# Decoder block on one core: key preparation at a later point, four PSUM banks for the score maxima, weighted sums in two parts

## The chip, the cores and the metric

The kernel runs on one NeuronCore of one Trainium2 chip. The metric is the device time of one execution, in microseconds (us).

## What is computed

A block of four layers over x (4 sequences of 256 tokens, width 256), each behind a layer norm and with a gate: a state-space layer on the context, a mixture of 8 experts in which all experts are computed, a cross attention with 32 heads of 8 numbers and rotated queries and keys, and a mixture of 8 experts with the best 2 of each token.

```python
x = x + tanh(g_xattn[0]) * state_space(ctx_1024, layernorm(x), ...)
x = x + tanh(g_ffn[0])   * ffn_0(layernorm(x), Wg, Wu, Wd, Wr, temperature)
x = x + tanh(g_xattn[1]) * attention(layernorm(x), ctx_1024, pos, pos, Wq, Wkv, Wout, bout)
x = x + tanh(g_ffn[1])   * ffn_1(layernorm(x), gate_w, gate_b, w1, b1, w2, b2)

# ffn_0: all 8 experts, F = 256
weights = golden_weights(x, Wr, temperature)     # sigmoid of the router, a zone, the best two as a fallback
h = silu(einsum('btd,edf->betf', x, Wg)) * einsum('btd,edf->betf', x, Wu)
out = einsum('bte,betd->btd', weights, einsum('betf,efd->betd', h, Wd))

# attention: 32 heads of 8
q = apply_axial_rope((x @ Wq).reshape(b, n, 32, 8), pos)
k, v = split(ctx @ Wkv); k = apply_axial_rope(k.reshape(b, 256, 32, 8), pos)
w = softmax(einsum('bqhd,bkhd->bhqk', q, k) / sqrt(8))
out = einsum('bhqk,bkhd->bqhd', w, v).reshape(b, n, 256) @ Wout + bout
```

## The kernel before

Each engine has a program written out by hand (`@block.sync`, `@block.vector` and so on, from L1702); semaphores order them. TensorE is PE, VectorE is DVE, ScalarE is ACT, GpSimd is POOL. PSUM is one tensor `ps` of 8 banks, 128 x 512 floats each.

**First expert layer.** After the state-space layer PE projects keys and values (`kv_pe`, L867, L873) and ACT copies them out (L896, L899). DVE normalises x: POOL computes `rstd` (L184), DVE scales eight tiles (`ln_scale`, L179), PE transposes (L192), ACT copies (L200). PE makes the router's logits (`gate0_pe`, L557). ACT splits the transposed x and the first expert's weights into a high part (L622, L633), takes the tanh (table load L565, L569); DVE subtracts for the low parts (`split_x_dve` L627, `low_dve` L638). DVE also writes `before_all`, eight copies of a constant (L583), which `top2` multiplies with (L531); then comes the router's chain (L588 to L596, `top2` L528 to L535), the first expert's hidden values (`hidden0`, L766), and the rest of the router (L600 to L614). `moe0_pe` issues, per half of an expert's tokens ("turn"), 24 products for gate and up (`up`, L712) and 24 for down (`down`, L724). `up` waits for the low part of the weights (L638), `down` for those of the hidden values and of the down weights (`down_parts_dve`, L673 and L668). The semaphore `M["dn"]` counts `down`s, and starts at 2.

**Keys.** `keys_pool` (L930) runs on POOL after the `rstd` of the second layer norm: constants (L934 to L938), per half of the heads two products and a sum over 128 x 1024 (L943, L944, L946), and eight masked copies of the keys, `km` (L950). It waits for the end of the state-space layer (`S["yT"]`, L933). Attention needs its results.

**Attention.** 8 units (a batch entry and half of the heads), 4 steps each: `STEPS` = 32. `att_pe` (L981) has:
- `A(s, r)` (L999): scores with queries in rows, for the maxima. It goes into a ring of banks 4 to 6 (`ring_bank`, L978); DVE reduces each to its maxima (`head_max`, L1173), and so frees the bank. The ring also takes the transposed maxima (`max_rows` L1009, read at L1191) once per unit, and the transposed outputs (`outputs` L1057, read at L1203 and L1207).
- `B(s, half, scores)`: two scores with keys in rows (L1023), between them and the last part the `A`s of step s + 5, then two products that subtract the maxima ("picks", L1030). Scores use banks 0 to 3 in pairs; ACT takes the exponential of a pair (L1132).
- `PV(g)` (L1046): the weighted sums of a step, over both key chunks (`kc`), in bank 7; ACT copies them out (`rows_out_act`, L1148).

A row group holds 32 of PE's rows: the two scores of a `B` and two `A`s use four different ones. The last five steps have no `A`. `ring_places` (L962) gives each user of the ring its number.

Of the kernel before, what the change touches and what calls it, by code (L numbers as in the profile page):

```python
# [7 lines left out]
ALU = mybir.AluOpType  # L8
# [6 lines left out]
P = 128  # L15
# [5 lines left out]
EXPERTS = 8  # L21
# [45 lines left out]
def program(nc, a, out):  # L67
    ctx = ExitStack()
    with ctx:
# [435 lines left out]
        before_all = sb("before_all", [P, NT, EXPERTS * EXPERTS])  # L505
# [14 lines left out]
        def top2(dve, score, mask):  # L520
# [10 lines left out]
            then(dve, v.tensor_tensor(pair_eq[:, :, :], pair_eq[:, :, :], before_all[:, :, :], ALU.mult))  # L531
# [43 lines left out]
        def gate0_dve(dve):  # L575
# [6 lines left out]
            for t in range(NT):  # L582
                link(v.tensor_copy(before_all[:, t, :], before[:, :, :].rearrange("p e j -> p (e j)")))  # L583
# [346 lines left out]
        def keys_pool(pool):  # L930
            g = nc.gpsimd
            pool.wait_ge(T["marks"], 16)
            pool.wait_ge(S["yT"], BATCH)  # L933
# [43 lines left out]

        def ring_bank(n):  # L978
            return 4 + n % 3

        def att_pe(pe):  # L981
# [9 lines left out]
            def A(s, r):  # L991
# [4 lines left out]
                if n >= 3:  # L996
                    pe.wait_ge(T["ring"], n - 2)
# [5 lines left out]
            def max_rows(U):  # L1003
# [3 lines left out]
                pe.wait_ge(T["ring"], n - 2)  # L1007
# [5 lines left out]
            def B(s, half, scores):  # L1013
# [3 lines left out]
                p = 2 * s + half  # L1017
                if p >= 2:
                    pe.wait_ge(T["exp"], p - 1)
                k0 = b * SEQ + kc * P  # L1020
                for i in range(2):
                    r = 2 * (1 - half) + i
                    nc.tensor.matmul(ps[:, 2 * (p % 2) + i, :], group(kT, r)[:, un, k0:k0 + P],  # L1023
# [4 lines left out]
                for i in range(2):  # L1028
                    r = 2 * (1 - half) + i
                    mm = nc.tensor.matmul(ps[:, 2 * (p % 2) + i, :], group(pick, r)[:, jp, :],  # L1030
                                          group(mT, r)[:, U % 2, :, :].rearrange("p j q -> p (j q)"),
                                          start=False, stop=True, skip_group_check=True)
                mm.then_inc(T["B"], 1)

            def PV(g):
# [7 lines left out]
                for kc in range(2):  # L1043
                    for r in range(4):
                        head = 16 * un + 4 * r + 2 * jp + jj
                        mm = nc.tensor.matmul(ps[32 * r:32 * r + HD + 1, 7, 0:256], v9[:, 2 * b + kc, head, :],  # L1046
                                              probs[:, o % 2, kc, 1 - r // 2, r % 2, jj, :], start=(kc == 0), stop=(kc == 1),
                                              skip_group_check=True)
# [756 lines left out]
```

## Time and profile before

| | us |
|---|---|
| median of 3 runs | 829.92 (828.96 to 831.23) |
| the profiled execution's own time | 827.53 |
| its span | 825.7 |
| PE busy | 658.9 (80%) |
| DVE busy | 534.1 (65%) |
| ACT busy | 344.5 (42%) |
| POOL busy | 166.5 (20%) |
| mean granted clock of PE, of full speed | 0.901 |

Busy time counts when an engine has an instruction in work; matmuls are pipelined. The chain that ended last is followed back from the last instruction, and names what each step waited for: PE 65%, DVE 17%, POOL 4% of the span. A row of the timeline gives start, duration, engine, line, operation, output and input, and a count where instructions of one kind are merged; in brackets the idle time before it and what ended that. A float product on PE is recorded as two instructions.

### The profile page before, as it was taken

The page shows a single profiled execution, that of the slowest core. Times are in us where ns is not written, and L with a number is a line of the kernel's source. Part 1 is how long each engine was busy: PE and PEld are TensorE (multiplying, and loading weights), DVE is VectorE, ACT ScalarE, POOL GpSimd, SP SyncE. Part 2 cuts the span into 40 slices and gives each one's busy share as a digit, 9 for nine tenths or more (in the row PEclk, how much of TensorE's full clock was granted, in tenths as well). Part 3 has the DMA queues.
Part 4 walks back from the last instruction along what each step waited for, and adds up shares of the span by engine and source line. Part 5 has one row for each costly group of instructions (what it writes and reads, how often), then busy time and mean ns, then how long its engine had stood idle before and what let it go on. Part 6 is the DMA issues. An engine that isn't in the chain of part 4 may idle for free.

```text
span 825.7 us, 10446 instructions
## 1 busy us (share of the span) xinstructions
PE 658.9 (80%) x3440; PEld 430.7 (52%) x3441; DVE 534.1 (65%) x918; ACT 344.5 (42%) x458; POOL 166.5 (20%) x116
## 2 busy tenths in 40 slices
PE   1443766668589999976889999998725999999983
PEld 1111222224568888873344444434524888888872
DVE  3479999996985566645656767642464665556634
ACT  1244544455333333323325444454104556655630
POOL 0710655554910000000000000000002322222200
PEclk9965999999589999988759999999756999999996
DMA  4100000002001121002000000001803911111004
GB/s 92 38 0 0 0 0 0 0 0 77 25 1 39 42 72 38 13 0 102 0 1 1 1 2 1 2 1 57 310 0 117 327 60 38 35 35 38 26 19 159
DMA packets 32186, 36.59 MB, mean 44 GB/s; under 512 B 6761, under 2 KB 28508, under 8 KB 32156
## 3 DMA queue, kind: packets, MB, share of 16 engines
q1 hardware_dynamic: 29948, 30.16, 11.3%
q0 software_dynamic: 2208, 6.03, 2.3%
q8 instruction: 18, 0.29, 0.1%
q14 instruction: 12, 0.10, 0.0%
HBM read 31.08 MB, written 5.11 MB: 44 GB/s over the span
## 4 chain that ended last, share of the span: by engine, by line
PE 65%; DVE 17%; issue 8%; POOL 4%; DMA 2%; ACT 2%; SPq 1%; DVEq 0%; POOLq 0%; ACTq 0%
PE ps L712 10%; PE ps L1559 10%; PE ps L1544 8%; PE ps L1023 7%; PE ps L724 6%; PE ps L999 5%; DVE arena_high L323 5%; PE ps L1046 4%; POOL arena_high L442 3%; PE ps L1553 2%; PE ps L987 2%; DMA posT<-in_fside_BxSx 2%; DVE arena L271 2%; DVE xn L179 2%; PE ps L1057 1%
## 5 line engine op out<-in xcount | busy, mean ns | idle before, releaser
L1173 DVE TENSOR_REDUCE arena<-ps 128x2 f32<-128x512 f32 x128 | 82.5, 686 | 47.8 <-PE ps L999 47.7
L712 PE MATMUL ps<-xr,gu_r 128*128 128x512 f32 x384 | 95.0, 405 | 7.2 <-DVE gu_r L638 3.9
L999 PE MATMUL ps<-arena 32*128 32x512 f32 x256 | 97.5, 706 | 3.2 <-DVE arena L1173 3.2
L1132 ACT ACTIVATE arena_high<-ps 128x1024 f32<-128x1024 f32 x64 | 65.5, 1023 | 82.8 <-PE ps L1030 79.5
L1649 DVE TENSOR_TENSOR up_r<-arena,up_r 128x1024 fp32r<-128x1024 f32 x46 | 56.2, 1224 | 65.2 <-ACT up_r L1601 65.2
L1559 PE MATMUL ps<-arena,arena_high 128*128 x368 | 85.0, 385 | 2.3 <-ACT arena_high L1611 2.3
L184 POOL TENSOR_TENSOR rstd<-vareps,minushalf 128x8 f32<-128x8 f32 x4 | 8.5, 2133 | 387.5 <-DVE vareps L174 387.5
L712 PEld LDWEIGHTS ps<-xr,gu_r 128*128 128x128 f32 x384 | 74.0, 196 | 23.2 <-DVE gu_r L638 4.0
L389 PE MATMUL ps<-arena_high,ident 128*128 128x512 f32 x128 | 61.9, 606 | 24.9 <-POOL arena_high L442 24.9
L1023 PE MATMUL ps<-arena 32*128 32x512 f32 x256 | 77.8, 671 | 0.5 <-DVE arena L1191 0.5
L1559 PEld LDWEIGHTS ps<-arena,arena_high 128*128 128x128 f32 x368 | 69.4, 193 | 11.3 <-issue 2.5
L442 POOL TENSOR_TENSOR arena_high<-arena_high,arena 128x1024 f32<-128x1024 f32 x32 | 63.9, 1998 | 50.0 <-DVE arena_high L323 39.0
L1544 PE MATMUL ps<-up_r,xt_r 128*128 128x512 f32 x276 | 71.3, 408 | 3.0 <-DVE xt_r L1652 3.0
L1544 PEld LDWEIGHTS ps<-up_r,xt_r 128*128 128x128 f32 x276 | 51.7, 194 | 14.1 <-DVE up_r L1649 2.3
L1601 ACT CAST up_r<-arena 128x1024 fp32r x46 | 48.3, 1052 | 15.0 <-DVEq L1447 15.0
L724 PE MATMUL ps<-d_r,h_r 128*128 128x256 f32 x384 | 50.9, 291 | 4.3 <-DVE h_r L673 4.3
L1611 ACT ACTIVATE arena_high<-arena_high 128x512 f32<-128x512 f32 x46 | 28.3, 633 | 61.6 <-DVE arena_high L1663 61.6
L724 PEld LDWEIGHTS ps<-d_r,h_r 128*128 128x128 f32 x384 | 50.3, 199 | 5.8 <-DVE h_r L673 4.5
L389 PEld LDWEIGHTS ps<-arena_high,ident 128*128 128x128 f32 x128 | 22.9, 189 | 51.6 <-POOL arena_high L442 34.0
L750 ACT ACTIVATE arena<-ps 128x512 f32<-128x512 f32 x32 | 19.1, 598 | 63.3 <-PE ps L712 63.3
L999 PEld LDWEIGHTS ps<-arena 32*128 32x128 f32 x256 | 33.6, 201 | 22.6 <-DVE arena L1173 19.4
L766 DVE TENSOR_TENSOR arena<-arena,ps 128x512 f32<-128x512 f32 x32 | 21.8, 685 | 32.5 <-ACT arena L750 32.5
(282 smaller groups left out, 1067.4 us busy)
## 6 DMA issues: line engine op xcount, KB each, us to landing
arena<-in_L_ffn_w SPq DMA_DIRECT2D x16, 1024.0 KB, 7.9
arena<-in_L_ffn_Wg SPq DMA_DIRECT2D x8, 256.0 KB, 2.9
arena<-in_L_ffn_Wu SPq DMA_DIRECT2D x8, 256.0 KB, 3.5
arena<-in_L_ffn_Wd SPq DMA_DIRECT2D x8, 256.0 KB, 2.7
X<-in_x SPq DMA_DIRECT2D x1, 1024.0 KB, 6.3
xn_d<-xn SPq DMA_DIRECT2D x1, 1024.0 KB, 4.9
xn<-y_d SPq DMA_DIRECT2D x2, 512.0 KB, 4.4
xnT<-y_d SPq DMA_DIRECT2D x2, 512.0 KB, 6.6
```

Of the source, the lines that this page charges most:

```text
L389: mm = nc.tensor.matmul(ps[:, 4 + 2 * e + th, :], ident[:, :], hC[:, e, th * 512:(th + 1) * 512], start=False, stop=False, skip_group_chec ...
L442: nc.gpsimd.tensor_tensor(hC[:, e, :], h[:, e, :], c_sb[:, s, :], ALU.mult).then_inc(S[f"hC{e}"], 1)
L712: mm = nc.tensor.matmul(ps[:, 2 * f + g, :], gu_r[:, slot, wp, g, c, f * P:(f + 1) * P], xr[:, xp, c, th * 512:(th + 1) * 512], start=(c = ...
L724: mm = nc.tensor.matmul(ps[:, 4 + 2 * th + t // 2, (t % 2) * 256:(t % 2) * 256 + 256], h_r[:, th, hp, f, t * P:(t + 1) * P], d_r[:, wp, f, :],
L999: nc.tensor.matmul(ps[:, ring_bank(n), :], group(qT, r)[:, un, q0:q0 + P], group(km, r)[:, un, b, 2 * jp:2 * jp + 2, :].rearrange("p j k - ...
L1023: nc.tensor.matmul(ps[:, 2 * (p % 2) + i, :], group(kT, r)[:, un, k0:k0 + P], group(qm, r)[:, un, b, 2 * jp:2 * jp + 2, :].rearrange("p j ...
L1132: nc.scalar.activation(probs[:, o % 2, kc, half, :, :, :].rearrange("p r j q -> p (r j q)"), ps[:, 2 * (p % 2):2 * (p % 2) + 2, :].rearran ...
L1173: v.tensor_reduce(out, ps[:, ring_bank(n), :].rearrange("p (j k) -> p j k", j=2), AX.X, ALU.max, negate=True).then_inc(T["ring"], 1)
L1544: mm = nc.tensor.matmul(ps[:, half, :], xt_r[:, x, c, :], up_r[:, w, c, half * 512:(half + 1) * 512], start=(k == 0), stop=(k == len(parts ...
L1559: mm = nc.tensor.matmul(ps[:, 4, 0:DM], h1[:, f, :], w_sb[:, bass.ds(e, 1), 1, f * DM:(f + 1) * DM].rearrange("p o n -> p (o n)"), start=( ...
L1601: nc.scalar.copy(up_r[:, 0, :, half * 512:(half + 1) * 512], up_weights(e, half)).then_inc(M["w_hi"], 1)
L1649: v.tensor_tensor(up_r[:, 1, :, at], up_weights(e, half), up_r[:, 0, :, at].bitcast(F32), ALU.subtract).then_inc(M["w_lo"], 1)
```

## The change

Three edits:
1. `before_all` and its eight copies go; `top2` reads `before` with a repeated index.
2. `keys_pool` waits for `M["dn"]` to reach 3, so for the first `down`, and no longer for the end of the state-space layer.
3. The ring has four banks, 4, 5, 6 and 0. Scores have three, 1 to 3, each alone: each pick signals, each exponential takes one bank of 512, and a score waits for the exponential three before it. `PV` is split by key chunk: chunk 1 of step s - 2 behind the first `B` of a step, chunk 0 of step s - 1 behind the second and the outputs. The copy out (`rows_out_act`) stands between the second and third exponential of a step. The fourth `A` waits until DVE has read bank 0.

```diff
@@ top2, gate0_dve
-        before_all = sb("before_all", [P, NT, EXPERTS * EXPERTS])
-            then(dve, v.tensor_tensor(pair_eq[:, :, :], pair_eq[:, :, :], before_all[:, :, :], ALU.mult))
+            lower_no = before[:, :, :].rearrange("p e j -> p (e j)").unsqueeze(1).to_broadcast([P, NT, EXPERTS * EXPERTS])
+            then(dve, v.tensor_tensor(pair_eq[:, :, :], pair_eq[:, :, :], lower_no, ALU.mult))
...
-            for t in range(NT):
-                link(v.tensor_copy(before_all[:, t, :], before[:, :, :].rearrange("p e j -> p (e j)")))
@@ keys_pool
-            pool.wait_ge(S["yT"], BATCH)
+            pool.wait_ge(M["dn"], 3)
@@ ring and scores
+        RING = (4, 5, 6, 0)
-            return 4 + n % 3
+            return RING[n % len(RING)]
+        def ring_free(n):
+            return n - len(RING) + 1
+        def score_bank(m):
+            return 1 + m % 3
@@ A, max_rows, outputs
-                if n >= 3:
-                    pe.wait_ge(T["ring"], n - 2)
+                if n == 3:
+                    pe.wait_ge(T["rope"], 10)
+                if ring_free(n) > 0:
+                    pe.wait_ge(T["ring"], ring_free(n))
@@ B
-                p = 2 * s + half
-                if p >= 2:
-                    pe.wait_ge(T["exp"], p - 1)
                 for i in range(2):
-                    r = 2 * (1 - half) + i
-                    nc.tensor.matmul(ps[:, 2 * (p % 2) + i, :], group(kT, r)[:, un, k0:k0 + P],
+                    r, m = 2 * (1 - half) + i, 4 * s + 2 * half + i
+                    if m >= 3:
+                        pe.wait_ge(T["exp"], m - 2)
+                    nc.tensor.matmul(ps[:, score_bank(m), :], group(kT, r)[:, un, k0:k0 + P],
...
-                mm.then_inc(T["B"], 1)
+                                     start=False, stop=True, skip_group_check=True).then_inc(T["B"], 1)
@@ PV
-            def PV(g):
+            def PV(g, kc):
-                pe.wait_ge(T["exp"], 4 * o + 4)
-                if g:
+                pe.wait_ge(T["exp"], 8 * o + 4 * kc + 4)
+                if g and kc == 0:
                     pe.wait_ge(T["o"], g)
@@ the loop over steps
                 B(s, 0, early)
                 if s >= 2:
-                    PV(s - 2)
+                    PV(s - 2, 1)
                 if s % 4 == 3 and U + 1 < UNITS:
                     max_rows(U + 1)
                 B(s, 1, late)
                 if s >= 3:
                     outputs(s - 3)
+                if s >= 1:
+                    PV(s - 1, 0)
@@ att_act
-                for half in range(2):
-                    p = 2 * s + half
-                    act.wait_ge(T["B"], p + 1)
+                for k in range(4):
+                    m = 4 * s + k
+                    if k == 2 and s >= 2:
+                        rows_out_act(act, s - 2)
+                    act.wait_ge(T["B"], m + 1)
```

The program of PE in a middle step of attention, before:

```order
L1023 MATMUL ps<-arena 128x512 x2
L999 MATMUL ps<-arena 128x512 x2
L1030 MATMUL ps<-arena 128x512 x2
L1046 MATMUL ps<-arena_high,arena 9x256 x8
L1023 MATMUL ps<-arena 128x512 x2
L999 MATMUL ps<-arena 128x512 x2
L1030 MATMUL ps<-arena 128x512 x2
L1057 MATMUL ps<-ident,arena 128x128 x2
```

And the same step with the change (L1031 are the scores, L1008 the `A`s, L1038 the picks, L1052 the weighted sums, L1064 the outputs):

```order
L1031 MATMUL ps<-arena 128x512 x2
L1008 MATMUL ps<-arena 128x512 x2
L1038 MATMUL ps<-arena 128x512 x2
L1052 MATMUL ps<-arena_high,arena 9x256 x4
L1031 MATMUL ps<-arena 128x512 x2
L1008 MATMUL ps<-arena 128x512 x2
L1038 MATMUL ps<-arena 128x512 x2
L1064 MATMUL ps<-ident,arena 128x128 x2
L1052 MATMUL ps<-arena_high,arena 9x256 x4
```

Half of the eight weighted sums moved behind the outputs; nothing else moved.

The program of POOL where the keys are prepared, with the semaphores that each instruction waits for, before:

```order
L184 TENSOR_TENSOR rstd<-vareps,minushalf 128x8 [waits ln_var]
L934 MEMSET arena 128x1024 [waits ssm_yT,att_marks]
L935 CAST arena<-ident 128x128
L937 CAST arena<-marks 128x128 x2
L938 MEMSET arena 128x256
L943 TENSOR_TENSOR arena<-arena 128x1024 [waits att_raw,att_sin]
```

and with the change:

```order
L184 TENSOR_TENSOR rstd<-vareps,minushalf 128x8 [waits ln_var]
L932 MEMSET arena 128x1024 [waits moe0_dn,att_marks]
L933 CAST arena<-ident 128x128
L935 CAST arena<-marks 128x128 x2
L936 MEMSET arena 128x256
L941 TENSOR_TENSOR arena<-arena 128x1024 [waits att_raw,att_sin]
```

The order is the same; the whole preparation stands behind a later signal, of PE's first `down`.

## Rows read from the trace of the kernel before

**Rows 1.** Timeline, normalisation, router and first expert: start us, us, engine, line, operation.
```profile
201.52 9.75 DVE L179 TENSOR_SCALAR xn<-X,meanvar,rstd 128x256 f32<-128x256 f32 x8 [1.78 <-POOL rstd L184]
203.87 2.49 POOL L943 TENSOR_TENSOR arena<-arena 128x1024 f32<-128x1024 f32 x1
205.56 1.08 ACT L200 COPY xnT<-ps 128x512 f32<-128x512 f32 x2
...
211.45 8.05 DVE L583 COPY before_all<-before 128x64 f32<-128x64 f32 x8
...
213.81 2.00 ACT L622 CAST xr<-xnT 128x1024 fp32r<-128x1024 f32 x2
...
216.77 1.28 ACT L565 ACT_TABLE_LOAD   x1
...
223.78 8.38 PE L712 MATMUL ps<-xr,gu_r 128*128 128x512 f32 x24 [3.86 <-DVE gu_r L638]
...
242.66 3.03 PE L724 MATMUL ps<-d_r,h_r 128*128 128x256 f32 x24
```
**Rows 2.** Timeline, like work elsewhere, where POOL is idle.
```profile
378.34 2.67 DVE L179 TENSOR_SCALAR xn<-X,meanvar,rstd 128x256 f32<-128x256 f32 x8 [1.77 <-POOL rstd L184]
...
605.47 0.23 DVE L528 TENSOR_TENSOR pair_gt<-arena_high 128x64 f32<-128x64 f32 x1
...
609.93 0.19 DVE L535 TENSOR_SCALAR arena_high<-rank 128x64 bf16<-128x64 f32 x1
```
**Rows 3.** One line's instructions: duration ns min/median/max, first and last start.
```profile
L638 DVE TENSOR_TENSOR gu_r<-arena,gu_r x8: 1216/1218/2050, 221.7 to 344.6; 128x1024 fp32r<-128x1024 f32 x8
```
```profile
L950 POOL TENSOR_SCALAR arena<-arena,marks x8: 1111/1120/3216, 218.3 to 229.1; 128x1024 f32<-128x1024 f32 x8
```
**Rows 4.** Chain that ended last, in the expert stage: start us, us, what.
```profile
259.56 2.87 PE ps L724 x24
262.43 5.50 PE ps L712 x24
```
**Rows 5.** Timeline, one middle step of attention.
```profile
483.60 0.70 PE L1023 MATMUL ps<-arena 32*128 32x512 f32 x2
...
484.79 1.29 DVE L1173 TENSOR_REDUCE arena<-ps 128x2 f32<-128x512 f32 x2 [1.37 <-PE ps L999]
484.87 0.20 PEld L1057 LDWEIGHTS ps<-ident,arena 128*128 128x128 f32 x2 [0.64 <-issue]
...
484.98 1.02 ACT L1132 ACTIVATE arena_high<-ps 128x1024 f32<-128x1024 f32 x1 [1.19 <-PE ps L1030]
485.24 0.70 PE L1023 MATMUL ps<-arena 32*128 32x512 f32 x2
...
486.07 0.76 PE L999 MATMUL ps<-arena 32*128 32x512 f32 x2
...
487.19 1.05 PE L1046 MATMUL ps<-arena_high,arena 128*9 128x256 f32 x16
488.17 0.70 PE L1023 MATMUL ps<-arena 32*128 32x512 f32 x2
```
**Rows 6.** Timeline: transposed maxima, and the start of two late steps without `A`.
```profile
474.14 0.40 PE L1009 MATMUL ps<-arena 128*128 128x128 bf16 x4
...
552.11 1.13 PE L1023 MATMUL ps<-arena 32*128 32x512 f32 x4
...
556.00 1.13 PE L1023 MATMUL ps<-arena 32*128 32x512 f32 x4
```
**Rows 7.** Costliest groups on the page: an activation of 128 x 512 from PSUM.
```profile
L750 ACT ACTIVATE arena<-ps 128x512 f32<-128x512 f32 x32 | 19.1, 598 | 63.3 <-PE ps L712 63.3
```
**Rows 8.** Timeline: the fourth `A`, and the first `B`.
```profile
395.71 1.16 PE L999 MATMUL ps<-arena 32*128 32x512 f32 x2 [1.05 <-DVE arena L1173]
...
416.70 1.22 PE L1023 MATMUL ps<-arena 32*128 32x512 f32 x2 [0.52 <-DVE arena L1191]
```
**Rows 9.** Windows: length, then busy us and count of PE, PEld, DVE, ACT, POOL, clock, DMA.
```profile
412.00:440.00 28.00, 25.79 (x143) 11.79 (x142) 17.15 (x36) 8.65 (x10) 0.00 (x0) 0.66 0.00 1
```

More of the change, by code:

```diff
@@ L1006, in max_rows @@
                 pe.wait_ge(T["mp"], U + 2)
-                pe.wait_ge(T["ring"], n - 2)
+                pe.wait_ge(T["ring"], ring_free(n))
                 for k in range(4):
@@ L1028, in B @@
                 for i in range(2):
[L1029 to L1032, printed above, removed]
-                mm.then_inc(T["B"], 1)
-            def PV(g):
+                    r, m = 2 * (1 - half) + i, 4 * s + 2 * half + i
+                    nc.tensor.matmul(ps[:, score_bank(m), :], group(pick, r)[:, jp, :],
+                                     group(mT, r)[:, U % 2, :, :].rearrange("p j q -> p (j q)"),
+                                     start=False, stop=True, skip_group_check=True).then_inc(T["B"], 1)
+            def PV(g, kc):
                 o, jj = g // 2, g % 2
@@ L1039, in PV @@
                 b, un = U // 2, U % 2
-                pe.wait_ge(T["exp"], 4 * o + 4)
-                if g:
+                pe.wait_ge(T["exp"], 8 * o + 4 * kc + 4)
+                if g and kc == 0:
                     pe.wait_ge(T["o"], g)
[L1043 to L1048, printed above, removed]
-                mm.then_inc(T["pv"], 1)
+                for r in range(4):
+                    head = 16 * un + 4 * r + 2 * jp + jj
+                    mm = nc.tensor.matmul(ps[32 * r:32 * r + HD + 1, 7, 0:256], v9[:, 2 * b + kc, head, :],
+                                          probs[:, o % 2, kc, 1 - r // 2, r % 2, jj, :], start=(kc == 0), stop=(kc == 1),
+                                          skip_group_check=True)
+                if kc == 1:
+                    mm.then_inc(T["pv"], 1)
             def outputs(g):
@@ L1054, in outputs @@
                 pe.wait_ge(T["o"], g + 1)
-                pe.wait_ge(T["ring"], n - 2)
+                pe.wait_ge(T["ring"], ring_free(n))
                 for qt in range(2):
@@ L1090, in att_pe @@
                     outputs(s - 3)
-            for g in range(STEPS - 2, STEPS):
-                PV(g)
-                outputs(g - 1)
+                if s >= 1:
+                    PV(s - 1, 0)
+            PV(STEPS - 2, 1)
+            PV(STEPS - 1, 0)
+            outputs(STEPS - 3)
+            PV(STEPS - 1, 1)
+            outputs(STEPS - 2)
             outputs(STEPS - 1)
```

10 lines of the change are left out of this document (4 added, 6 removed).

## The prediction

> **What bounds the kernel now.** I read the timeline around each edit first, then the same operation where nothing stands beside it, then the chain that ended last. Two stretches matter.
>
> *Between the second layer norm and the first expert DVE is held up.* The eight scalings of x take 9.75 us there [rows 1]; at the next layer norm the same eight take 2.67 us [rows 2]. The eight copies into `before_all` take 8.05 us [rows 1], each only 64 numbers wide. What differs is POOL: it runs key preparation all the time (a product of 2.49 us stands right beside the scalings) [rows 1]. The split at L638 took 2.05 us once and 1.22 us in the median; a masked copy on POOL took 1.11 us in the median and 3.22 us once [rows 3]. So the two engines lock each other out for the length of an instruction, either way round. PE waits for this: its first expert product starts at 223.78 us [rows 1].
>
> *In attention PE is the bound, but not without pauses.* A middle step lasts 488.17 - 483.60 = 4.57 us [rows 5]. The second `B` of a step takes 484.87 - 483.60 = 1.27 us, the outputs 0.37, the first `B` of the next step 487.19 - 485.24 = 1.95, the weighted sums 0.98 [rows 5]. The two `B`s hold the same work. In the slower one, an `A` starts only at 486.07, when DVE has ended the two reductions that began at 484.79 and took 1.29 (L1173 to 486.08) [rows 5]: with three banks, that `A` needs the bank of the second reduction. That is a pause of 0.68 us. Late steps without `A` take 556.00 - 552.11 = 3.89 us [rows 6], which is 4.57 - 0.68: PE's own work.
>
> About 0.3% (2.5 us) is what a measurement of this kernel can tell from no change.
>
> **The change, part by part.**
>
> *1. before_all.* The copies take 8.05 us with POOL beside them. Once POOL is quiet DVE would have waited for ACT's split anyhow (below), so the removal is worth nothing on top of edit 2. The repeated index leaves L531 a product over 512 floats: 0.
>
> *2. Keys later, the gain.* DVE's scalings end at 201.52 + 2.67 = 204.2 us. PE can transpose the second half at once behind the first; ACT copies the first two pieces at 205.56 in 1.08 us [rows 1], so all four end at about 207.7. Then ACT's own work is the path: two splits 2.00, the weights' split and the table load (from 213.81 to 216.77 + 1.28 = 4.24 us in all) [rows 1], then the tanh of some 0.35: 207.7 + 4.6 = 212.3 us. DVE's low parts end beside that. PE starts its products at 212.4 and not 223.78: 11.4 us earlier. They take 8.38 us [rows 1], as the clock will be low after the same kind of gap: to 220.8. DVE's chain from tanh to the first hidden values is free of POOL. `top2` uncontended takes 609.93 + 0.19 - 605.47 = 4.65 us [rows 2], the operations ahead of it about 2.5: ready at 219.6, before PE is. The next 24 products need at least 5.50 us [rows 4], and the rest of the router and three splits on DVE follow the last hidden value: `down` starts at about 227.6 and not 242.66 [rows 1]. **Gain 15.0 us.** Bounds: 13 (logits of the router at a low clock, tanh later) to 16.5.
>
> *2b. Keys later, the price.* POOL now runs beside the expert stage: about 2.4 us of constants, six products of up to 2.49 and eight masked copies of 1.11 [rows 1, 3], some 26 us, from 231 to 257. Attention needs them 130 us later: no wait there. Behind POOL's wait stands only the `rstd` of the third layer norm, which is due later still. Beside it DVE has splits with both inputs in SBUF. Per turn of 5.50 + 2.87 = 8.37 us [rows 4] PE has no pause, so what counts is slack. The splits of hidden values have some 2 us of it. L638, once in two turns, has almost none (it ends some 0.4 us before PE starts at 262.43 [rows 4]). In 26 us it stands there once or twice. The longest wait is one POOL product, 2.49 - 0.4 = 2.1 us. I take **1.5 us**; ends 0 (POOL happens to wait instead, as in the 3.22 us row [rows 3]) and 4.2 (twice the longest).
>
> [...]
>
> *3. Four banks in the ring.* An `A` now needs the bank freed four earlier: in the pause above that is the first of the two reductions, done at 484.79 + 0.65 = 485.4, before the `A` can start. So the 0.68 us go. DVE has four reductions of 0.65 and 0.5 of outputs in a step, about 3.3 us with gaps: under PE's 3.9. Next is late:
>
> *3b. Three banks for scores.* The second score of a `B` waits for the first exponential of the `B` before. Count from the start of a step: outcome of the first `B` reaches ACT at 484.98 - 483.60 = 1.38 us [rows 5]; an exponential of 512 takes about 0.60 [rows 7]; so it is free at 2.0. PE starts the second `B` at 1.27 + 0.49 (half of the weighted sums) = 1.76, and its second score is due about 0.1 later: a new pause of about 0.2 us. For the `B` after, the outputs and the other half of the sums lie between (0.86 us): no pause. The step is 1.27 + 0.49 + 1.27 + 0.2 + 0.37 + 0.49 = **4.1 us**, 0.45 less than now. ACT has 4 x 0.60 + 0.37 = 2.8 us in it. Bounds per step: 0 (the exponentials cost as much as the ring did) to 0.68 (no pause).
>
> *3c. Sum over steps.* At full clock there are 22 steps with `A`. In 17 the gain is 0.45: 7.6 us. In five the transposed maxima (some 0.35 us, L1009 at 474.14 [rows 6]) lie between the `B`s and hide the exponential, but DVE has 1.2 us more to do there and runs late: 0.5 each, 2.5 us. The last five steps have no `A` and no pause now, and get the one of 0.2: -0.9. At the end half of the last sums is done earlier: +0.3. **9.5 us.**
>
> *3d. Before that.* The fourth `A` starts at 395.71, when the first reduction is done [rows 8]; now when bank 0 has been read, 0.6 us sooner. Over the twelve next, three banks leave DVE idle whenever PE's latency is longer than the reductions, worst at the low clock; a fourth bank takes away about 1.4 us of it. The first five steps run largely at the low clock (0.66 granted on average from 412 to 440 us [rows 9]), where PE's own work is the longer: about 2.4 us in all. **4.4 us**; ends 1 and 10, the latter if fuller work brings the clock back sooner.
>
> **Sum.** 15.0 - 1.5 + 9.5 + 4.4 = 27.4 us. The profiled execution (827.53) would become 800.1; the median shown is 2.4 us above it, so against 829.92 the forecast is **802.5 us**.
>
> **Rivals.**
> - *The exponentials take the place of the ring.* If the score released by the first exponential is late by 0.68 and not 0.2, no steady step gains. For it: three banks are one less than now, each exponential has its fixed part (0.60 for half of the elements that take 1.02 [rows 5, 7]), and the slack is only 0.1 to 0.2. Against: the row of 1.38 us and the half of the sums in between. 802.5 + 10 = 812.5. Chance 0.14.
> - *The clock comes back earlier.* The stretch from 412 to 440 has 0.66 [rows 9] and with four banks PE pauses less. Half of its 28 us at 0.66 regained is some 6 us: 796.5. Chance 0.18.
> - *POOL's lock costs the expert stage more*, every split held and the delays adding up past the slack: the 4.2 us, and 2 more: 807. Chance 0.07.
> - *It does not do what it says:* DVE is slow between 201 and 224 for another reason than POOL, and only `before_all` goes: 829.9 - 8 - 14 = 808. The locked pairs of rows speak against. Chance 0.02.
> - *Slower: the clock stays low in attention.* PE bounds a step with 3.9 us of work at full clock; at half, 7.8. The place is the middle of attention, where the clock is full now. Each step lost costs 3.9 us, so beyond 27.4 / 3.9 = 7 of 32 steps the kernel is slower; with ten, 841. For it: the clock is low early in attention, when PE pauses for the ring [rows 9]. Against: pauses get shorter, from 0.68 to 0.2. Chance 0.02. [...]
>
> **How the numbers follow.** The forecast has 0.57. The bounds of its terms, not all at one end, give 794 to 811. With the rivals at 796.5, 807, 808 and 812.5 the range of 8 in 10 is 794 to 813. Only the last rival is slower; no change needs all losses at once. Faster 0.97, within 0.3% 0.01, slower 0.02.
>
> **What would show it.** Right: the eight scalings near 2.7 us; first expert product about 11 us and first `down` about 15 us earlier; POOL's keys beside the expert stage, with one or two L638 of over 1.3 us; a middle step of 4.1 us, in which no PE wait ends on a reduction and a short one ends on an exponential; late steps of 4.1 us, longer than the 3.89 now. Wrong: a middle step near 4.57 us, a clock under full after 450 us, or a turn of the expert stage much over 8.37 us after POOL is done.

## The result, and the profile after

| | before | changed |
|---|---|---|
| median, us | 829.44 (828.63 to 831.23, 4 runs) | 803.92 (803.6 to 812.12, 4 runs) |
| ratio | | 0.9713 (95% interval 0.965 to 0.9777) |
| span of the profiled execution | 825.7 | 802.3 |
| mean granted clock | 0.901 | 0.914 |
| DVE busy | 534.1 | 519.3 |

Timed twice more beside the kernel before, the changed kernel took 808.86 us against 828.3 (ratio 0.978, 0.9708 to 0.9852), and 809.44 against 827.6 (0.9755, 0.9713 to 0.9796). Its 14 single times lie in two clusters, seven from 802.7 to 804.7 and seven from 809.0 to 815.8; the two profiled executions "changed" and "changed, again" below are of the first, "changed, third" is the slowest of the second. So the change is worth 18 to 25 us (medians timed together), and a single execution can be 10 us off.

The span in stages, each measured between the starts of two instructions in the timeline. "norm 2, 3, 4" is POOL's `rstd` (L184) of the second, third and fourth layer norm. The e-rows are the experiments further down.

| kernel | start of norm 2 | to first `down` | to norm 3 | to first `B` | to norm 4 | to the end | span |
|---|---|---|---|---|---|---|---|
| before | 199.81 | 42.85 | 133.99 | 40.05 | 172.17 | 236.83 | 825.7 |
| changed | 201.24 | 26.87 | 137.56 | 37.10 | 166.71 | 232.82 | 802.3 |
| changed, again | 201.52 | 26.91 | 137.66 | 37.15 | 166.70 | 232.66 | 802.6 |
| changed, third | 204.98 | 28.96 | 138.16 | 37.44 | 168.38 | 235.76 | 813.7 |
| e1 keys later | 204.63 | 28.91 | 138.20 | 39.80 | 173.29 | 233.17 | 818.0 |
| e2 no copies | 199.37 | 43.05 | 134.04 | 40.03 | 172.13 | 235.68 | 824.3 |
| e3 attention | 199.90 | 42.91 | 134.02 | 36.04 | 167.84 | 232.79 | 813.5 |
| e4 whole sums | 201.75 | 26.91 | 137.63 | 37.10 | 170.32 | 232.79 | 806.5 |
| e5 gated keys | 201.67 | 26.91 | 133.76 | 37.38 | 168.34 | 235.34 | 803.4 |
| e6 old banks | 199.94 | 26.91 | 137.60 | 41.19 | 163.00 | 235.76 | 804.4 |
| e7 ring of three | 199.17 | 26.91 | 137.60 | 41.20 | 175.05 | 235.47 | 815.4 |
| e11 four ahead | 202.36 | 28.95 | 134.03 | 36.07 | 165.83 | 232.36 | 799.6 |
| e12 ungated | 200.71 | 26.90 | 137.56 | 37.04 | 163.08 | 232.81 | 798.1 |

Before against changed, the stages differ by +1.43 - 15.98 + 3.57 - 2.95 - 5.46 - 4.01 us, which is -23.4, the difference of the spans. The third execution of the changed kernel shows how far the same program moves by itself: 3.7 us more ahead of norm 2, 2.1 up to the first `down`, 1.7 behind the first `B`, 2.9 behind norm 4.

*Up to the first `down`* (timeline, answers to [rows 1]):

```profile
202.95 2.67 DVE L179 TENSOR_SCALAR xn<-X,meanvar,rstd 128x256 f32<-128x256 f32 x8 [1.79 <-POOL rstd L184]
...
213.33 0.31 ACT L569 ACTIVATE arena<-ps,halfrt 128x64 f32<-128x64 f32 x1 [0.16 <-PE ps L557]
...
213.94 7.21 PE L710 MATMUL ps<-xr,gu_r 128*128 128x512 f32 x24 [0.71 <-ACT arena L569]
...
220.88 0.69 DVE L764 TENSOR_TENSOR arena<-arena,ps 128x512 f32<-128x512 f32 x1
...
221.62 5.73 PE L710 MATMUL ps<-xr,gu_r 128*128 128x512 f32 x24 [0.47 <-DVE arena L764]
...
228.11 3.13 PE L722 MATMUL ps<-d_r,h_r 128*128 128x256 f32 x24 [0.76 <-DVE h_r L671]
```

The scalings take 2.67 us, the first products start 0.61 us behind the start of tanh (L569), `top2` is done with the first hidden value right behind it at 220.88, and the second products (L710 at 221.62) have only 0.47 us of idle time before them.

*The keys beside the expert stage* (timeline, 240 to 249 us):

```profile
241.35 2.41 POOL L941 TENSOR_TENSOR arena<-arena 128x1024 f32<-128x1024 f32 x1
241.42 2.89 DVE L666 TENSOR_TENSOR d_r<-arena,d_r 128x512 fp32r<-128x512 f32 x1
...
243.71 2.82 POOL L942 TENSOR_TENSOR arena<-arena 128x1024 f32<-128x1024 f32 x1
244.24 3.38 DVE L671 TENSOR_TENSOR h_r<-arena,h_r 128x1024 fp32r<-128x1024 f32 x1
...
246.62 3.24 POOL L944 TENSOR_TENSOR arena<-arena 128x1024 f32<-128x1024 f32 x1
...
248.74 2.21 DVE L636 TENSOR_TENSOR gu_r<-arena,gu_r 128x1024 fp32r<-128x1024 f32 x1
```

This is what one engine holding up the other looks like. L666 starts 0.07 us behind POOL's L941 and ends at 244.31, 0.55 behind that product's end at 243.76: it waited for all of it, 2.89 us in place of the 0.68 of its line's median. L671 starts at 244.24, has POOL's next product in front of it, and takes 3.38 in place of 1.22. Both in a row make `down` at 247.76 wait 2.66 us, where before the change PE waited nowhere in this stage but ahead of the last `down`. That pause costs a second time (timeline of PE, and a window as explained below, 0.50 being the clock):

```profile
247.76 4.62 PE L722 MATMUL ps<-d_r,h_r 128*128 128x256 f32 x24 [2.66 <-DVE h_r L671]
252.22 5.63 PE L710 MATMUL ps<-xr,gu_r 128*128 128x512 f32 x24
```
```profile
248.00:251.00 3.00, 3.00 (x15) 3.00 (x15) 2.94 (x3) 1.05 (x1) 3.00 (x2) 0.50 0.00 0
```

From this `down` to the next products are 252.22 - 247.76 = 4.46 us, where a turn elsewhere has 2.87: 1.6 us more, with PE's clock at 0.50 right behind the pause. All eight profiled executions whose keys are prepared here without gates have this pause (2.63 to 2.67 us) and a dip behind it, to a mean of 0.50 to 0.61 over 3 us; in the other five the clock is 1.00 from 240 to 268 us. Counted from the first `down`, this `down` is 2.9 us later than before the change, the next products 4.5; 0.9 comes back behind the last `down` (not followed further), which leaves the 3.57 of the table.

*A middle step* (timeline, answers to [rows 5]; L1031 scores, L1052 sums, L1064 outputs):

```profile
452.75 0.70 PE L1031 MATMUL ps<-arena 32*128 32x512 f32 x2
...
454.02 0.62 PE L1052 MATMUL ps<-arena_high,arena 128*9 128x256 f32 x8
454.18 1.09 ACT L1145 ACTIVATE arena_high<-ps 128x512 f32<-128x512 f32 x2 [1.28 <-PE ps L1038]
...
454.57 0.95 PE L1031 MATMUL ps<-arena 32*128 32x512 f32 x2
...
456.10 0.44 PE L1064 MATMUL ps<-ident,arena 128*128 128x128 f32 x2
...
456.46 0.62 PE L1052 MATMUL ps<-arena_high,arena 128*9 128x256 f32 x8
...
457.01 0.70 PE L1031 MATMUL ps<-arena 32*128 32x512 f32 x2
```

The step lasts 457.01 - 452.75 = 4.26 us. The first `B` takes 1.27, half of the sums 0.55, the second `B` 456.10 - 454.57 = 1.53, outputs 0.36, the other half of the sums 0.55. The second `B` is 0.26 longer than the first: its second score needs the bank of the exponential that began at 454.18 and takes 0.59, so until 454.77.

*Late steps*, without `A` (timeline, answers to [rows 6]), 4.27 us and not 3.89:

```profile
538.49 1.13 PE L1031 MATMUL ps<-arena 32*128 32x512 f32 x4
...
542.76 1.13 PE L1031 MATMUL ps<-arena 32*128 32x512 f32 x4
```

*Ahead of the first `B` and behind it* (timeline of PE; answers to [rows 8]; L1018 are the transposed maxima, a mark in every fourth step):

```profile
385.20 1.12 PE L1008 MATMUL ps<-arena 32*128 32x512 f32 x2 [0.45 <-DVE arena L1177]
386.25 3.70 PE L994 MATMUL ps<-xnT,arena 128*128 128x512 f32 x8
...
401.64 0.61 PE L1018 MATMUL ps<-arena 128*128 128x128 bf16 x4 [1.68 <-DVE arena L1197]
402.77 1.22 PE L1031 MATMUL ps<-arena 32*128 32x512 f32 x2 [0.52 <-DVE arena L1202]
...
424.25 0.40 PE L1018 MATMUL ps<-arena 128*128 128x128 bf16 x4
...
441.69 0.40 PE L1018 MATMUL ps<-arena 128*128 128x128 bf16 x4
```

and the same marks before the change:

```profile
415.57 0.61 PE L1009 MATMUL ps<-arena 128*128 128x128 bf16 x4 [1.67 <-DVE arena L1186]
...
436.92 0.40 PE L1009 MATMUL ps<-arena 128*128 128x128 bf16 x4
...
455.53 0.40 PE L1009 MATMUL ps<-arena 128*128 128x128 bf16 x4
```

From the first mark to the second are 22.61 us, before 21.35; from the second to the third 17.44, before 18.61 (then 17.15 each time against 18.61).

*Windows* (length, busy of PE, PEld, DVE, ACT, POOL, clock, DMA; answers to [rows 9]):

```profile
402.00:412.00 10.00, 8.66 (x33) 2.96 (x30) 4.23 (x7) 1.50 (x3) 0.00 (x0) 0.50 0.00 0
412.00:420.00 8.00, 7.76 (x40) 2.50 (x44) 4.24 (x8) 2.96 (x7) 0.00 (x0) 0.59 0.01 2
420.00:424.00 4.00, 4.00 (x44) 1.50 (x36) 3.15 (x9) 2.60 (x6) 0.00 (x0) 1.00 0.00 0
432.00:540.00 108.00, 108.00 (x962) 39.32 (x954) 73.30 (x194) 60.96 (x126) 0.00 (x0) 1.00 0.01 1
```

The clock is 0.50 up to about 418.6 us, 16.9 us behind the first mark (before 15.2), and 1.00 from 420 through the rest of attention, although PE waits 0.26 us in a middle step.

### The profile page after: what moved, and what is told of

Same layout as the page of the kernel before. It is cut to its first block, busy times and chain, and to the rows that moved or that the text cites. A ratio compares the mean times of both kernels' runs of the same rounds, so it can differ in the third digit from the quotient of the medians.

```text
span 802.3 us, 10474 instructions
## 1 busy us (share of the span) xinstructions
PE 642.8 (80%) x3440; PEld 413.0 (51%) x3441; DVE 519.3 (65%) x910; ACT 348.4 (43%) x522; POOL 167.2 (21%) x116
## 4 chain that ended last, share of the span: by engine, by line
PE 67%; DVE 15%; issue 6%; POOL 4%; ACT 3%; DMA 2%; SPq 1%; DVEq 0%; POOLq 0%; ACTq 0%
PE ps L1570 10%; PE ps L710 10%; PE ps L1031 9%; PE ps L1555 8%; PE ps L722 6%; DVE arena_high L323 5%; PE ps L1052 4%; POOL arena_high L442 4%; PE ps L1564 2%; DMA posT<-in_fside_BxSx 2%; PE ps L1038 2%; PE ps L994 2%; DVE arena L271 2%; PE ps L1064 1%; PE ps L1008 1%
## 5 line engine op out<-in xcount | busy, mean ns | idle before, releaser
L1145 ACT ACTIVATE arena_high<-ps 128x512 f32<-128x512 f32 x128 | 69.5, 594 | 71.7 <-PE ps L1038 69.9
L710 PE MATMUL ps<-xr,gu_r 128*128 128x512 f32 x384 | 92.2, 396 | 1.2 <-ACT arena L569 0.7
L1031 PE MATMUL ps<-arena 32*128 32x512 f32 x256 | 86.3, 669 | 1.6 <-ACT arena_high L1145 1.1
L1008 PE MATMUL ps<-arena 32*128 32x512 f32 x256 | 78.7, 700 | 2.6 <-DVE arena L1184 2.2
L710 PEld LDWEIGHTS ps<-xr,gu_r 128*128 128x128 f32 x384 | 72.1, 191 | 16.4 <-DVE arena L764 0.9
L184 POOL TENSOR_TENSOR rstd<-vareps,minushalf 128x8 f32<-128x8 f32 x4 | 8.5, 2133 | 338.1 <-DVE vareps L174 338.1
L1555 PEld LDWEIGHTS ps<-up_r,xt_r 128*128 128x128 f32 x276 | 51.6, 194 | 13.9 <-DVE up_r L1660 2.3
L1031 PEld LDWEIGHTS ps<-arena 32*128 32x128 f32 x256 | 27.8, 191 | 29.9 <-ACT arena_high L1145 14.5
L774 DVE SCALAR_TENSOR_TENSOR X<-ps,comb,X 128x256 f32<-128x256 f32 x64 | 26.6, 477 | 24.1 <-PE ps L722 24.1
```

What stands on the lines that cost most here:

```text
L710: mm = nc.tensor.matmul(ps[:, 2 * f + g, :], gu_r[:, slot, wp, g, c, f * P:(f + 1) * P], xr[:, xp, c, th * 512:(th + 1) * 512], start=(c = ...
L1008: nc.tensor.matmul(ps[:, ring_bank(n), :], group(qT, r)[:, un, q0:q0 + P], group(km, r)[:, un, b, 2 * jp:2 * jp + 2, :].rearrange("p j k - ...
L1031: nc.tensor.matmul(ps[:, score_bank(m), :], group(kT, r)[:, un, k0:k0 + P], group(qm, r)[:, un, b, 2 * jp:2 * jp + 2, :].rearrange("p j q ...
L1145: nc.scalar.activation(probs[:, o % 2, kc, k // 2, k % 2, :, :].rearrange("p j q -> p (j q)"), ps[:, score_bank(m), :], ACT.Exp, scale=flo ...
L1555: mm = nc.tensor.matmul(ps[:, half, :], xt_r[:, x, c, :], up_r[:, w, c, half * 512:(half + 1) * 512], start=(k == 0), stop=(k == len(parts ...
```

## The experiments

**Edits 1 and 2 apart.** e1 is the kernel before with `pool.wait_ge(M["dn"], 3)`, e2 the kernel before without `before_all`.

> The kernel before with edit 2 alone: the key preparation waits for the first down, before_all and the attention stay as before. Theory (DVE and POOL held each other up between the second layer norm and the first expert): the first down comes some 15 to 16 us earlier although the eight copies into before_all are still there (they now take some 0.2 us each, 2 us and not 8), and the expert stage from first down to the third layer norm's rstd gets about 3.6 us longer: 829.5 - 16 + 3.6 = 817 us, 815 to 819. Rival (the copies themselves cost the 8 us): the copies still take near 8 us and the kernel ends near 825 us.

Measured: 816.68 us against 826.96, ratio 0.9858 (0.982 to 0.9896). The eight copies take 0.90 us in all and not 8.05, and the first `down` comes 28.91 us behind norm 2 and not 42.85. POOL was what held DVE; the rival falls. The sizes were somewhat off: 13.9 us earlier and not 15 to 16, and a price of 4.2 us and not 3.6. The 2.0 us to the changed kernel's 26.87 are not to be put down to edit 1: its third execution has no copies either and takes 28.96, with the same first products (8.36 us in both, 7.21 in the row above).

> The kernel before with edit 1 alone: the eight copies into before_all are gone, the key preparation stays where it was. Theory (ACT's splits and the tanh are next, so the copies are worth little): the first down comes 3 to 4 us earlier at most, the total is 825.5 to 827 us. Rival (DVE's copies are on the path as long as they last): the first down comes 8 us earlier, total 821.5 us. If edit 1 is worth nothing on top of edit 2, as the prediction had it, the gain here and the gain of edit 2 alone add up to more than both together bring.

Measured: 827.27 against 826.96, ratio 1.0009 (0.9992 to 1.0027): nothing, less than either theory said. The first products do start 2.4 us earlier behind norm 2 (21.56 against 23.97), but the first `down` does not (43.05 against 42.85). The timeline says why:

```profile
214.44 5.29 DVE L625 TENSOR_TENSOR xr<-xnT,xr 128x1024 fp32r<-128x1024 f32 x2 [3.37 <-ACT xr L620]
...
218.65 10.90 POOL L948 TENSOR_SCALAR arena<-arena,marks 128x1024 f32<-128x1024 f32 x8
...
220.80 1.04 DVE L586 TENSOR_SCALAR arena<-arena 128x64 f32<-128x64 f32 x1
...
220.93 8.02 PE L710 MATMUL ps<-xr,gu_r 128*128 128x512 f32 x24 [1.45 <-DVE gu_r L636]
...
221.87 1.08 DVE L587 TENSOR_SCALAR arena<-arena 128x64 f32<-128x64 f32 x1
```

DVE's low parts of x now take 5.29 us, where they took 2.35, and eight small operations of the router 0.8 to 1.1 each, two more than before (0.20 when alone). POOL has the same work to do, and other operations of DVE now stand beside it and are held. From the first products to the second are 13.63 us (220.93 to 234.56) and not 11.71, and the second ones run longer at the low clock (8.02 us, before 7.33; 0.50 in their first 3.4 us, before 0.61): 1.9 and 0.7 us given back, of 2.4 gained.

**Edit 3 alone.** e3 is the changed kernel with edits 1 and 2 undone.

> The kernel before with edit 3 alone: ring of four banks, scores alone in three banks, weighted sums in two parts; before_all and the early keys stay. Theory (what the two traces show from the third layer norm to the end of attention is the edit's: 3.0 us before the first B and 5.5 us behind it): total 829.5 - 8.5 = 821 us if the 4.0 us that the changed kernel gained behind attention are chance, 817 us if they belong to this edit. A middle step takes 4.26 us and a late one 4.27. Rival (part of the attention's gain came from the earlier stages, by way of the clock): less than 8.5, 823 to 825 us, with middle steps of 4.26 us all the same.

Measured: 816.21 against 826.96, ratio 0.9876 (0.9847 to 0.9905). From norm 3 to norm 4 it gains 212.22 - 203.88 = 8.3 us, as in the changed kernel (8.4), with the same steps, so this gain is the edit's and owes nothing to the earlier stages. 4.0 us more come behind attention, as there; but e1, without this edit, has 3.7 of them, so they do not belong to edit 3.

**What the price of the later keys is.** e5:

```diff
             for un in range(2):
+                pool.wait_ge(M["x_lo"], X_SPLITS + 3 * un + 3)
                 ra, rb = raw ...
...
+                pool.wait_ge(M["x_lo"], X_SPLITS + 3 * un + 9)
                 for j in range(4):
```

> The changed kernel, in which POOL's products and masked copies of the keys wait for chosen points of DVE's work in the expert stage (counted low parts of x and of the expert's weights), so that they fall into DVE's gaps. Theory (the price of the later keys, 3.6 us from first down to the third layer norm's input, is DVE's splits held by POOL's products): that stretch takes 134.0 us as before the change and not 137.6, and the total falls 3 to 3.5 us below the changed kernel's. Rival (the price has another cause, such as the clock or ACT's order): the stretch stays at 137.6 us and the total stays the same.

Measured: 804.67 (single times from 794.80 to 805.86) beside 808.86 of the changed kernel. The stretch takes 133.76 us and not 137.66: the price is gone to the last tenth, the clock's fall behind the pause with it (1.00 throughout from the first `down` to 350 us). The line of L671 (ns min/median/max), in the changed kernel and in this one:

```profile
L671 DVE TENSOR_TENSOR h_r<-arena,h_r x16: 1207/1217/3382, 226.8 to 355.8; 128x1024 fp32r<-128x1024 f32 x16
```
```profile
L671 DVE TENSOR_TENSOR h_r<-arena,h_r x16: 1208/1215/1220, 227.2 to 352.0; 128x1024 fp32r<-128x1024 f32 x16
```

That cause is shown. By time alone this run does not show it: its profiled execution lost 1.6 us in the first four steps of attention (24.25 us between the first marks) and 2.7 behind attention, where the router's logits ran at a clock of 0.50 (7.00 us). Not every line of DVE is held: in the changed kernel L764 and L774, which read one input from `ps`, keep their 0.69 and 0.48 us beside POOL's products (at most 0.689 in all 32 and 0.485 in all 64), where L666 and L671 took the 2.89 and 3.38 us above.

**What in edit 3 gives the steps their gain.** e4 has the sums whole, behind the first `B`; e7 has `RING = (4, 5, 6)`; e6 has edits 1 and 2, the old banks, and of edit 3 only the following, with the copy out between the two exponentials of a step (its counts and the last steps follow from this):

```diff
-                    PV(s - 2)
+                    PV(s - 2, 1)
...
+                if s >= 1:
+                    PV(s - 1, 0)
```

> The changed kernel with the weighted sums whole again, 16 matmuls behind the first B of a step; ring of four and three score banks stay. Theory (a middle step is PE's own work and a short wait for an exponential): splitting costs 0.12 us per step (0.55 twice and not 0.98 once), and whole sums ahead of the second B cover its wait for the exponential, while a wait of 0.2 to 0.3 us moves to the first B of the next step, which has only the outputs (0.37) ahead: step 1.27 + 0.98 + 1.27 + 0.37 + 0.3 = 4.19 us, total some 2 us under the changed kernel, 801 to 803 us. Rival (the split between both gaps is what keeps the wait short): the wait in front of the first B grows to 0.5 us or more, a step takes 4.4 us, and the total is 807 us or more.

Measured: 810.22, ratio 0.9793 (0.9739 to 0.9847), beside 0.9713 to 0.978 of the changed kernel. A step takes 4.27 us, the wait for the exponential is 0.37 (the first `B` has 452.32 - 450.68 = 1.64 for 1.27). The step came between the two expectations (4.19 and 4.4). The total lies where the rival had it, but the two intervals overlap, so by time alone e4 is not told from the changed kernel. By the stages the split brings a middle step nothing, a step with transposed maxima 0.25 (4.60 against 4.35), and the first four steps 2.1 us (24.76 between the first marks against 22.61, with the clock at 0.50 up to 20.5 us behind the first mark and not 16.9).

> The kernel before with edits 1 and 2 and with the weighted sums in two parts (and the copy out between a step's two exponentials), but with the old banks: a ring of three, scores in four banks and pairs. Theory (what the old step waited 0.68 us for is DVE's second reduction, and half of the sums put between the two Bs on either side gives it the time): step 4.3 us as with the change, transposed maxima 17.2 to 17.4 us apart, total within 2 us of the changed kernel. Rival (only the fourth bank takes that wait away): step 4.57 us as before plus 0.12 for the split, maxima 18.6 us or more apart, total 8 us above the changed kernel.

Measured: 806.15 (ratio 0.975, 0.97 to 0.98) against 808.86 of the changed kernel. The theory holds, and more than it said; a middle step (timeline; L1021 scores, L1043 sums, L1055 outputs) lasts 4.13 us:

```profile
452.99 0.70 PE L1021 MATMUL ps<-arena 32*128 32x512 f32 x2
...
454.38 0.62 PE L1043 MATMUL ps<-arena_high,arena 128*9 128x256 f32 x8
...
454.93 0.70 PE L1021 MATMUL ps<-arena 32*128 32x512 f32 x2
...
456.21 0.44 PE L1055 MATMUL ps<-ident,arena 128*128 128x128 f32 x2
...
456.57 0.62 PE L1043 MATMUL ps<-arena_high,arena 128*9 128x256 f32 x8
...
457.12 0.70 PE L1021 MATMUL ps<-arena 32*128 32x512 f32 x2
```

The ring costs 0.12 (first `B` 1.39), the exponential nothing. So with the sums in two parts neither a fourth bank nor single scores are needed: the marks are 17.13 us apart, as with the change (17.15). From norm 3 to norm 4 it takes 204.19, the changed kernel 203.81, but otherwise spread: 4.1 us more ahead of the first `B`, 3.7 less behind it (2.4 of these in the first four steps, where its clock of 0.50 ends 13 us behind the first mark and not 16.9).

> The changed kernel with a ring of three banks (bank 0 unused), single score banks and split sums kept. Theory (the fourth bank is worth little once the sums are split, and the wait for the exponential is there anyway): step 4.3 to 4.5 us, total 0 to 6 us above the changed kernel; the prologue loses the 3.0 us that the fourth bank gave there. Rival (the fourth bank is what gives the step its gain): the 0.68 us come back, step 4.9 us, total 15 us above.

Measured: 816.99, ratio 0.9859 (0.9838 to 0.9881), 8 us above the changed kernel's median, between the two expectations (12.8 by the profiled executions). A step takes 4.42 us, as the theory had it: both waits, 0.11 for the ring and 0.3 for the exponential. Ahead of the first `B` it lost 4.1 us, not 3.0, and from there to norm 4 8.4, of which 3.8 lie in the first four steps. The clock stays low longest here, at 0.50 up to 23 us behind the first mark (26.45 us between the first marks).

**What the fourth bank does ahead of the first `B`.** e12 is e6 with four banks for the first 16 `A`s alone; e11 has the gates of e5 as well.

```diff
-            return 4 + n % 3
+            return (4, 5, 6, 0)[n % 4] if n < 16 else 4 + n % 3
...
-                if n >= 3:
-                    pe.wait_ge(T["ring"], n - 2)
+                if n == 3:
+                    pe.wait_ge(T["rope"], 10)
+                if n >= 4:
+                    pe.wait_ge(T["ring"], n - 3 if n < 16 else n - 2)
```

> The kernel before with edits 1 and 2, POOL's keys gated into DVE's gaps, the weighted sums in two parts, the old banks (ring of three, scores in four banks and pairs), and a fourth bank in the ring only for the 16 As ahead of the first B. Theory (the split gives the steps their gain, the fourth bank is worth some 4 us ahead of the first B and nothing behind it, the lock costs 3.8 us): from the third layer norm's rstd to the first B 37.2 us and not 41.2, from first B to the fourth layer norm's rstd some 163 us, from first down to the third layer norm 133.8: a span of 797 us if the stretch behind attention takes 235.5 and 794 if it takes 232.7, so some 7 us under the changed kernel in the same call. Rival (the four banks ahead only bring the clock's return at another point, and give back behind the first B what they gain ahead of it, as 37.1 + 166.7 against 41.2 + 163.0 could be read): 166 us and more behind the first B, span 800 or more, within 3 us of the changed kernel.

> The same without the gates on POOL. Theory (the stages add up): 3.8 us more from first down to the third layer norm's rstd (137.6), the rest as in the kernel beside it, total 3 to 4 us above it, and 3 to 4 us below the changed kernel. Rival (the fourth bank ahead of the first B is worth nothing in sum): the same time as the changed kernel, with over 166 us behind the first B.

> The changed kernel beside these two, for its own spread. Theory (its executions differ by the clock in short stretches behind the expert stage and behind attention, by 2 to 4 us each): single times between 802 and 815 us, median 804 to 809, some 20 to 25 us under the kernel before. If the profiled run has 232.7 us behind attention a third time, that stretch goes with this kernel and is no chance.

Measured: e11 795.94 (ratio 0.9623, 0.9586 to 0.9659), e12 799.79 (0.967, 0.9633 to 0.9707), the changed kernel 809.44 (0.9755). e11 beats both kernels, and e12 by what the gates are worth (3.85, expected 3 to 4). Both gain more on the changed kernel's median than expected, 13.5 and 9.7 us for 7 and 3 to 4; against the lower half of that kernel's times (802.7 to 804.7) they gain 7 to 9 and 3 to 5. Between e6 and e12 the program differs ahead of the first `B` only. Timeline of PE there, e6 and then e12:

```profile
384.61 1.12 PE L997 MATMUL ps<-arena 32*128 32x512 f32 x2 [1.05 <-DVE arena L1175]
385.66 5.40 PE L985 MATMUL ps<-xnT,arena 128*128 128x512 f32 x8
390.99 1.13 PE L997 MATMUL ps<-arena 32*128 32x512 f32 x6
...
404.52 0.61 PE L1007 MATMUL ps<-arena 128*128 128x128 bf16 x4 [1.68 <-DVE arena L1188]
```

```profile
384.66 1.12 PE L999 MATMUL ps<-arena 32*128 32x512 f32 x2 [0.44 <-DVE arena L1170]
385.71 3.70 PE L985 MATMUL ps<-xnT,arena 128*128 128x512 f32 x8
389.34 1.14 PE L999 MATMUL ps<-arena 32*128 32x512 f32 x8
...
401.09 0.61 PE L1009 MATMUL ps<-arena 128*128 128x128 bf16 x4 [1.68 <-DVE arena L1190]
```

From norm 3 (364.45 in e6, 365.17 in e12) the fourth `A` comes 0.67 us earlier. The last projection takes 3.70 us and not 5.40, and the clock is 1.00 there, where e6 has 0.77 and 0.80 in the two windows of 4 us from 384.5 on. The twelve `A`s take 11.75 and not 13.53. Together 4.15, and none of it is given back: 163.08 us behind the first `B` against 163.00. The rival falls for e12. For e11 it is left half standing: its profiled execution has 36.07 ahead and 165.83 behind, with the low clock reaching 5.8 us further behind the first mark, and a span only 2.7 us under the changed kernel's; yet its median is the lowest. The changed kernel's own expectation was missed: 18 us under the kernel before and not 20 to 25, and the stretch behind attention took 235.76 us in the profiled execution, not 232.7 a third time.

The changed kernel once more, beside e5 to e7 (808.86 us, 19.4 under the kernel before and not 25):

> The changed kernel once more, beside the others of this call, since its own runs had a single time of 812 us among three of 804. Theory: its time beside the kernel before is 25 us shorter again, and the stretch behind attention (from the third layer norm's rstd to the end) takes 232.8 us again, not 236.8. If that stretch varies between runs of one kernel, the 4.0 us gained there are chance; if the four kernels of this call with early third layer norms all have 232.8 or 233, it hangs on when that stretch begins.

It has 232.66 us behind attention, but e5, e6 and e7, whose third layer norm is as early, have over 235. So the stretch does not hang on that moment alone.

**Behind attention.** All kernels have the same instructions there. Seven executions took 232.4 to 233.2 us, six 235.3 to 236.8, and the changed kernel stands in both groups: 232.82, 232.66, 235.76. So 3 of the 4.0 us that were gained there come and go within one program, and the gain is not shown to be the change's. Most of it is one place, the router's logits of the last layer: 32 products take 4.74 us in the changed kernel, 4.71 again, 4.66 in e12, and 7.00 before and in e6. In the latter the clock is 0.50 all through, in the former it is 0.77 or 0.78 in that window. It is not the only place: e7 has 4.05 us there (0.90), and still 235.47 behind attention. e1 has 7.00 there and makes up for it later: 0.7 us from 42 to 50 us behind norm 4 (a clock of 1.00 for 0.92), the rest over 209 us behind norm 4, where the kernel before has a dip in the clock, to 0.50 for 3.4 us, that e1 has not, and in the last small products. What sets the moment was not tried. The code there doesn't: it is the same in e6 and e12, and in the three executions of the changed kernel.

## Why the prediction was right, and where only its sum was

802.5 us was forecast and 803.92 measured; 806.9 is the median of all 14 single times, two of which lie above 813. That the first median came within 1.4 us of the forecast is partly luck: the later two were 808.86 and 809.44. The 0.3% that the prediction took for what a measurement can tell is too little for this kernel. In the spans 27.4 us were forecast and 23.4 came. The terms were further off than that: the price of the later keys came 2.1 us higher, attention brought 5.5 less, and 1.4 were lost ahead of norm 2. These were covered in part by 1.0 more up to the first `down` and by 4.0 behind attention, which the prediction did not have at all and which is luck too, as far as the runs show. The mechanism of the gain up to the first `down`, the largest term, was right.

- *Step 1* (before_all worth 0 on top of edit 2): right, as far as e1 and the changed kernel's third execution show it (28.91 with the copies, 28.96 without); nothing alone too (e2).
- *Step 2* (gain 15.0): 15.98. Products 12.7 us behind norm 2, and no wait between first and second products, as worked out. The router's operations ahead of `top2` took 216.18 - 213.67 = 2.51 us and `top2` 220.85 - 216.18 = 4.67, as in the sum. The first products took 7.21 us, not 8.38: the clock was 0.50 up to 217 us, 0.95 in the next 2 and then 1.00. Before the change it was 0.50 from 216 to 228 us, ahead of PE's pause of 3.86 us, in it and behind it, and 1.00 from 229.5; hence the 8.38. The low clock behind a gap that the sum reckoned with is there in the third execution: 0.95 on average from 214.0 to 217.9 us, then 0.50 up to 224, and the products start at 218.63 behind a pause of 1.91 us. There the products took 8.36 and the gain was 13.9, within the bounds of 13 to 16.5.
- *Step 2b* (price 1.5): the failed term. It measured 3.57, near the upper end of 4.2. Step 2b gave "the splits of hidden values some 2 us" of slack and looked at L638 alone. But the holds came as a chain: L666 and L671 stand in a row, 2.2 us each, and each starts just behind POOL's next product. The sum of the two passed the slack, as the rival on POOL's lock had it, by 2.66 us; and the clock of 0.50 behind the pause, which the step did not have, took 1.6 more. e5 shows that the holds are the cause: with L671 at 1.22 us at most, there is no pause and the clock is 1.00.
- *Step 3* (a fourth bank takes 0.68 us away): the pause went, but the bank is not what it took. e6 has the same spacing of the marks without it. The step counted the reduction's wait in a program in which only the bank had changed; the halves of the sums on both sides give DVE that time by themselves. Each does it alone: four banks with whole sums (e4) lose the 0.68 too, but then wait 0.37 for the exponential.
- *Step 3b* (pause 0.2, step 4.1): mechanism right to a tenth. The first exponential ended 454.77 - 452.75 = 2.02 us into the step (forecast 2.0), the pause is 0.26. The term that was off is half of the sums: 0.55 us each and not 0.49, half of the 0.98 that all of them take together. Step 4.26, so 0.31 less than before and not 0.45; a late step 4.27, so 0.38 more and not 0.2.
- *Step 3c* (9.5): 7.8 in the 24 steps between second and last mark (110.97 to 103.19) and -1.1 in the late ones. So 6.7.
- *Step 3d* (4.4): ahead of the first `B` 2.95 here, 4.0 in e3 and 4.15 from e6 to e12, of which 1.7 is the projection at a higher clock (3.70 us at 1.00 in e12, 5.40 at 0.77 and 0.80 in e6). The idle time that the step saw in the twelve `A`s is largest at the low clock, as it said: before the change PE waited 0.77 us for a reduction at a clock of 0.92 and 1.40 at 0.50, where DVE stood idle for 0.97 us twice. The first four steps brought -1.3, not +2.4. There the low clock reached 1.7 us further behind the first mark, worth some 0.8 (an estimate: a `B` and half of the sums take 425.88 - 422.47 = 3.41 us at 0.50 in e7 and 1.27 + 0.55 = 1.82 at 1.00 in the changed kernel, so 47% of the time is lost). But the gain is missing without that too: e12, whose low clock ends 1.7 us sooner than before the change, takes 20.37 us from first to second mark for 21.35, hardly more than the clock explains. So 1.7: within its ends, near the lower.
- *The rivals*: the exponential's pause stayed at 0.26 and not 0.68; the clock came back later behind the first mark, not earlier; the lock cost more than the term, by delays that add up as that rival says, but 3.57 and not 6.2; the middle of attention kept 1.00 from 432 to 540 us with its pause of 0.26 us in a step, so no slower case (by the 3.41 us for 1.82, PE's own 3.9 us would be 7.3 at a clock of 0.50, an estimate; that rival took 7.8); and POOL was the reason of the slow stretch (e1), so the change does what it says.

## What to carry to other kernels

Where one engine held up another here, removing instructions that were held brought nothing, since the next ones were held in their place (e2, ratio 1.0009); moving the instructions that held them did (e1, 0.9858). The new neighbours must be counted as a chain, not one by one, and the pause of PE cost more than its length: 2.66 us of waiting and 1.6 at a clock of 0.50 behind it. When an edit changes order and buffers together, try the order alone: here the buffers were needed for 16 instructions out of 128. And where a clock swings, a sum that fits the total proves little; compare stage by stage.

## What the runs showed that was not expected

- Small operations on DVE were held as long as large ones beside POOL's masked copies: 64 numbers wide, 1.04 to 1.08 us for 0.20 alone (e2), so 0.85 more; a split of 1024 numbers (L638 before the change) 2.05 for 1.22, so 0.83 more.
- The granted clock differs between executions of one kernel in short stretches behind a pause, by 1.7 to 2.9 us each (the changed kernel's third execution against its first: first products 8.36 us for 7.21, with a clock of 0.50 for 5.4 us of them and not 3.1; the last router's logits 7.00 at 0.50 for 4.74 at 0.77). Where it came back at the start of attention is not set by the program of attention alone, and no experiment settles what sets it: it went from 0.50 to 1.00 about 15 us behind the first mark before, 17 with the change, 13 in e6 and e12, 19 in e11 (the same attention as e12), 20.5 in e4 and 23 in e7.
